# Perceiver block: the half-exchanged third chunk of each absorbed query written by TensorE

## The diff under test

TensorE writes the chunks to four half banks instead of three: the first holds chunk 2 with its halves exchanged (two products of 64 columns of weights, one for each half of the partitions), and chunks 0, 1, 2 follow. Read from the second half bank on, PSUM holds chunks 0, 1, 2 for the cosines; read from the first on, it holds the turned chunk 2, and chunks 0 and 1. The sine table is laid out by the host in the order of chunks 2, 1, 0, so that one VectorE instruction of 768 columns makes all sine products. GpSimd adds them chunk by chunk, in reversed order, with three instructions of 256 columns where there were two of 384. The counts of the semaphores follow.

```diff
--- before.py
+++ after.py
@@ -492,10 +492,10 @@
             def query_sum(h):
 
                 if 0 <= h < XH:
-                    pool.wait_ge(qrot_done, 5 * (h + 1))
-                    for x in range(2):
-                        part = slice(x * QC * TOK // 2, (x + 1) * QC * TOK // 2)
-                        nc.gpsimd.tensor_tensor(qrope[:, h % 4, part], qrope[:, h % 4, part], qrot[:, h % 2, part],
+                    pool.wait_ge(qrot_done, 2 * (h + 1))
+                    for c in range(QC):
+                        part, turned = slice(c * TOK, (c + 1) * TOK), slice((QC - 1 - c) * TOK, (QC - c) * TOK)
+                        nc.gpsimd.tensor_tensor(qrope[:, h % 4, part], qrope[:, h % 4, part], qrot[:, h % 2, turned],
                                                 ALU.add).then_inc(qrope_done, 1)
 
             for p in range(STEPS):
@@ -636,9 +636,9 @@
                             pe.wait_ge(qhk_copied, XH // 2)
                             pe.wait_ge(qfac_done, 1)
                         if j == 2:
-                            pe.wait_ge(qrot_done, 5 * (XH - 1))
+                            pe.wait_ge(qrot_done, 2 * (XH - 1))
                         if j == 4:
-                            pe.wait_ge(qrot_done, 5 * XH)
+                            pe.wait_ge(qrot_done, 2 * XH)
                     if j % 2 == 0:
                         wait(pe, row_copied, 4 * row + j // 2 - 2)
                     o = bank(score_bank(s) + j % 2)
@@ -701,17 +701,21 @@
                     if h % WQG == 0:
                         pe.wait_ge(wkcq_in[h // WQG], 16)
                     pe.wait_ge(qhk_copied, h // 2 + 1)
-                    wait(pe, qrot_done, 5 * (h - 1))
+                    wait(pe, qrot_done, 2 * (h - 1))
+                    wk = wkcq_sb[:, h // WQG % 2, h % WQG, :]
+                    o = (2 + h % 2 * 2) * 512
                     for c in range(QC):
-                        o = (2 + h % 2 * 2) * 512 + c * TOK
-                        last = nc.tensor.matmul(ps[:, o:o + TOK], wkcq_sb[:, h // WQG % 2, h % WQG, c * 128:(c + 1) * 128],
-                                                qhk[:, h, :], start=True, stop=True)
+                        nc.tensor.matmul(ps[:, o + (c + 1) * TOK:o + (c + 2) * TOK], wk[:, c * 128:(c + 1) * 128],
+                                         qhk[:, h, :], start=True, stop=True)
+                    for a, b in ((0, 64), (64, 0)):
+                        last = nc.tensor.matmul(ps[a:a + 64, o:o + TOK], wk[:, 256 + b:256 + b + 64], qhk[:, h, :],
+                                                start=True, stop=True)
                     last.then_inc(qbig_done, 1)
                 h = p - 5
                 if h % 2 == 0 and 0 <= h < XH:
                     if h % (XH // 2) == 0:
                         pe.wait_ge(wqr_in[h // (XH // 2)], 32)
-                    pe.wait_ge(qrope_done, 2 * (h + 2))
+                    pe.wait_ge(qrope_done, 3 * (h + 2))
                     wait(pe, qpart_done, h - 1)
                     for c in range(QC):
                         for a in range(2):
@@ -1300,16 +1304,12 @@
                         dve.wait_ge(qtab_in, 32)
                     dve.wait_ge(qbig_done, h + 1)
                     wait(dve, qr_done, h - 3)
-                    wait(dve, qrope_done, 2 * (h - 1))
+                    wait(dve, qrope_done, 3 * (h - 1))
                     o = (2 + h % 2 * 2) * 512
-                    nc.vector.tensor_tensor(qrope[:, h % 4], ps[:, o:o + QC * TOK], qcos_sb[:, :], ALU.mult)\
+                    nc.vector.tensor_tensor(qrope[:, h % 4], ps[:, o + TOK:o + (QC + 1) * TOK], qcos_sb[:, :], ALU.mult)\
                         .then_inc(qrot_done, 1)
-                    for a, b in ((0, 1), (1, 0)):
-                        nc.vector.tensor_tensor(qrot[:, h % 2, a * TOK:(a + 1) * TOK], ps[:, o + b * TOK:o + (b + 1) * TOK],
-                                                qsin_sb[:, a * TOK:(a + 1) * TOK], ALU.mult).then_inc(qrot_done, 1)
-                    for a, b in ((0, 64), (64, 0)):
-                        nc.vector.tensor_tensor(qrot[a:a + 64, h % 2, 2 * TOK:], ps[b:b + 64, o + 2 * TOK:o + 3 * TOK],
-                                                qsin_sb[b:b + 64, 2 * TOK:], ALU.mult).then_inc(qrot_done, 1)
+                    nc.vector.tensor_tensor(qrot[:, h % 2], ps[:, o:o + QC * TOK], qsin_sb[:, :], ALU.mult)\
+                        .then_inc(qrot_done, 1)
                 if p - 2 in KEY_STEP:
                     n = KEY_STEP.index(p - 2)
                     dve.wait_ge(kmul_done, 2 * n + 2)
@@ -1531,8 +1531,7 @@
     cos, sin = _rotation(TOK, DCQ)
     sin = np.concatenate([-sin[:, :half], sin[:, half:]], axis=1)
     qcos = cos[:, order].T.reshape(QC, 128, TOK)
-    qsin = sin[:, order].T.reshape(QC, 128, TOK).copy()
-    qsin[2] = np.concatenate([qsin[2, 64:], qsin[2, :64]])
+    qsin = sin[:, order].T.reshape(QC, 128, TOK)
     kc, ks = _rotation(KEYS, DC)
     ks = np.concatenate([-ks[:, :DC // 2], ks[:, DC // 2:]], axis=1)
     ac, as_ = _rotation(TOK, ROT)
@@ -1543,7 +1542,7 @@
     laid = {
         "ctxT": np.asarray(ctx_512)[0].T,
         "kcos": kc.T, "ksin": ks.T,
-        "qcos": qcos.transpose(1, 0, 2).reshape(128, -1), "qsin": qsin.transpose(1, 0, 2).reshape(128, -1),
+        "qcos": qcos.transpose(1, 0, 2).reshape(128, -1), "qsin": qsin[::-1].transpose(1, 0, 2).reshape(128, -1),
         "wq": wq.reshape(DK, 128, XH // 4, 4 * HK).transpose(2, 1, 0, 3),
         "wkcq": np.asarray(L0_xattn_w_kc_q)[:, :, order].transpose(1, 0, 2),
         "wqr": np.asarray(L0_xattn_W_qr)[:, order, :].reshape(XH // 2, 2, QC, 128, RR).transpose(3, 1, 0, 2, 4).reshape(128, 2, -1, RR),
```

## The program it belongs to

```python
q_hk = (hidden_q @ Wq.T).reshape(Bv, Sv, H, K)            # 16 heads of 128
q_big = jnp.einsum('bshk,hkq->bshq', q_hk, w_kc_q)        # the absorbed query, 384 wide
q_big = _apply_rope(q_big, sin_q[None, :, None, :], cos_q[None, :, None, :])
...
q_r = jnp.einsum('bshq,hqr->bhsr', q_big, W_qr)           # 64 wide
k_r = jnp.einsum('bld,hdr->bhlr', kv_r, W_kr)
scores = jnp.einsum('bhsr,bhlr->bhsl', q_r, k_r)

def _rotate_half(x):
    half = x.shape[-1] // 2
    return jnp.concatenate([-x[..., half:], x[..., :half]], axis=-1)
def _apply_rope(x, sin, cos):
    return x * cos + _rotate_half(x) * sin
```

## The kernel as it stood

| | |
|---|---|
| time, median of 3 runs | 564.34 us (562.43 to 564.46) |
| span of the profiled execution | 564.2 us |
| busy: TensorE, VectorE, ScalarE, GpSimd | 528.2, 468.4, 366.0, 159.0 us |
| first absorbed-query product (L707) starts | 18.5 us |
| TensorE busy from 22 to 40 us, granted clock there | 15.80 us of 18.00, 0.91 |
| first score product (L647) starts | 88.15 us |
| last pair's product L718 starts | 92.34 us |

### Profiler output for the unedited kernel

One profiled execution on the slowest core, in us unless ns is written; L12 is line 12 of the kernel. 1 busy time (PEld: TensorE's weight loads), 2 busy tenths in 40 slices (PEclk: granted clock), 3 DMA queues, 4 the chain that ended last, 5 costly groups with the idle time before them and its releaser, 6 DMA issues.

```text
span 564.2 us, 10021 instructions
## 1 busy us (share of the span) xinstructions
PE 528.2 (94%) x3799; PEld 353.0 (63%) x3803; DVE 468.4 (83%) x708; ACT 366.0 (65%) x447; POOL 159.0 (28%) x202
## 2 busy tenths in 40 slices
PE   7899976799999999999999999999997998999996
PEld 3767643366666666666667666766676784455443
DVE  3566997999989999999999999999996447478686
ACT  2125433888788688688688787787786444886441
POOL 2378965101202202202202202202000001496501
PEclk9989999999999999999999999999998998999999
DMA  8979468399999999999999999999999997500001
GB/s 314 345 259 288 156 116 220 87 200 196 198 195 200 202 197 203 208 209 212 203 204 195 203 204 194 198 210 195 204 198 178 226 416 305 238 1 1 1 0 38
DMA packets 287806, 107.41 MB, mean 190 GB/s; under 512 B 276896, under 2 KB 277920, under 8 KB 286368
## 3 DMA queue, kind: packets, MB, share of 16 engines
q1 hardware_dynamic: 287776, 107.01, 87.6%
HBM read 37.26 MB, written 0.52 MB: 67 GB/s over the span
## 4 chain that ended last, share of the span: by engine, by line
PE 57%; DVE 17%; POOL 8%; DMA 6%; issue 6%; ACT 4%; SPq 0%; ACTq 0%; DVEq 0%; POOLq 0%
PE ps L665 15%; PE ps L667 8%; PE ps L647 7%; PE ps L649 7%; PE ps L648 7%; DMA pT<-split 6%; POOL qrope L498 5%; DVE rows L1273 4%; DVE split L1255 3%; PE ps L767 3%; POOL keys L509 2%; POOL stage L510 1%; PE ps L876 1%; PE ps L615 1%; PE ps L617 1%
## 5 line engine op out<-in xcount | busy, mean ns | idle before, releaser
L665 PE MATMUL ps<-pT,VH 128*128 128x256 f16 x1024 | 196.6, 274 | 2.1 <-DMA pT<-split 2.0
L667 PE MATMUL ps<-pT,VL 128*128 128x128 f16 x1024 | 183.3, 220 | 0.0
L1273 DVE TENSOR_SCALAR_CACHE_REDUCE rows<-ps,qback 128x1024 f32<-128x1024 f32 x128 | 163.5, 1280 | 16.0 <-PE ps L649 15.9
L1033 ACT ACTIVATE split<-rows,rz 128x2048 f16<-128x2048 f32 x64 | 124.7, 1994 | 67.8 <-DVE rz L1221 67.7
L1255 DVE SCALAR_TENSOR_TENSOR split<-rows,rz,split 128x2048 f16<-128x2048 f32 x64 | 150.3, 2350 | 1.3 <-issue 1.2
L1019 ACT ACTIVATE rows<-rows,negm 128x2048 f32<-128x2048 f32 x64 | 127.2, 1987 | 0.2 <-DVE negm L1278 0.2
L665 PEld LDWEIGHTS ps<-pT,VH 128*128 128x128 f16 x1024 | 100.5, 98 | 42.6 <-DMA pT<-split 4.8
L667 PEld LDWEIGHTS ps<-pT,VL 128*128 128x128 f16 x1024 | 100.6, 98 | 27.5
L528 POOL TENSOR_TENSOR ctx_c<-acc 128x128 f32<-128x128 f32 x32 | 24.7, 772 | 296.8 <-ACT acc L1008 296.8
L647 PE MATMUL ps<-KH,qcur 128*128 128x512 f16 x256 | 97.1, 379 | 3.3 <-DVE rows L1273 3.3
L649 PE MATMUL ps<-KH,qcur 128*128 128x512 f16 x256 | 97.0, 379 | 0.0
(11 more groups left out here) (175 smaller groups left out, 638.3 us busy)
## 6 DMA issues: line engine op xcount, KB each, us to landing
w_sb<-w SPq DMA_DIRECT2D x3, 2816.0 KB, 15.6
wq_sb<-wq SPq DMA_DIRECT2D x4, 1024.0 KB, 7.3
wo_sb<-wo SPq DMA_DIRECT2D x16, 256.0 KB, 4.2
wkcq_sb<-wkcq SPq DMA_DIRECT2D x4, 768.0 KB, 10.3
keys<-ctxT SPq DMA_DIRECT2D x8, 256.0 KB, 7.1
stage<-ctxT SPq DMA_DIRECT2D x16, 128.0 KB, 9.0
stage<-kcos SPq DMA_DIRECT2D x8, 256.0 KB, 9.0
stage<-ksin SPq DMA_DIRECT2D x8, 256.0 KB, 9.5
```

The lines of the kernel that those rows point to most:

```text
L665: nc.tensor.matmul(bank(6 + r % 2, 0, 256), VH[:, 4 * b + k, :], p.rearrange("p x q -> p (x q)"), start=(b == 0 and k == 0), stop=False)
L667: last = nc.tensor.matmul(bank(6 + r % 2, 0, 128), VL[:, 4 * b + k, :], p[:, 0, :], start=False, stop=(b == 7 and k == 3))
L1033: nc.scalar.activation(split[:, split_slot(r, half), :, 0, :], rows[:, k, half * 2048:(half + 1) * 2048].rearrange("p (b k) -> p b k", k=1 ...
L1273: nc.vector.tensor_scalar(rows[:, k, c * 1024:(c + 1) * 1024], ps[:, score_bank(s) * 512:(score_bank(s) + 2) * 512], qback[:, r // 2:r // ...
```

## Timing with the edit

Change in run time: -0.38%.

The changed kernel takes 561.9 us (median of 22 runs, 559.88 to 564.43), the kernel before in the same jobs 563.72 us (22 runs). The ratio is 0.9962, with a 95% interval of 0.9944 to 0.9979: about 2.1 us faster, 1.2 to 3.2. The prediction was 566.0 us, slower by 1.7 us, with a range from 562.8 to 568.8. It stood on 564.34 us for the kernel before, the median of three runs; with all 22 that is 563.72 us, so 0.6 us of the 4.1 us between forecast and result is the starting point.

What follows compares the result with a forecast made beforehand. The prologue was held bound by TensorE from 40 to 58 us and by VectorE from 66.5 us. Early pairs cost 4.5 us, the late stretch gained 2.8: 564.3 + 1.7, about 566.0 us, between 562.8 and 568.8.

Steps and rivals of the forecast that it cites:

- both terms: Prologue: a late gain of 2.8 us net from 66.5 us on, and early pairs' cost of 4.5 us before it.
- its way to the other side: Prologue: first twelve heads find more gaps, late VectorE saving of 3.8 us comes through, kernel takes 561 us; no separate chance.
- VectorE's saving: Prologue sine products: one 768-column instruction replaces four small ones, 25.4 to 15.2 us, 10.2 us less, 0.64 per head.
- The price of a pair: TensorE in the prologue: the turned chunk adds four instructions at 0.135 us, 0.54 us a head, 8.7 us in all.
- GpSimd's price: Prologue sums: same elements in 48 instructions for 32, some tenths of a microsecond per head; GpSimd not full.
- What the early pairs would cost: TensorE before 66.5 us: twelve heads' pairs add 6.5 us, of which 2 us fall into gaps before 40 us.
- The idle time that VectorE caused late: From 66.5 to 92 us: 5 us of TensorE's 6.7 us idle time gone, against 2.2 us for the last four heads' pairs.
- the supposed floor of 1.7 us: From 66.5 to 92 us: TensorE idle time held to remain, put down to the last sums and ScalarE's copies.
- the late term: From 66.5 to 92 us: 5 us of idle time gone less 2.2 us of pairs, a net gain of 2.8 us.
- the early one: Before 66.5 us: pairs of twelve heads cost 6.5 us less 2 us in gaps, 4.5 us.

## Looking back

### Why the time came out below the prediction

The main cause of the measured outcome: the last heads of the prologue were bound by VectorE, and with the shorter sine product that stretch became 4.8 us shorter, the new TensorE pairs of its own four heads included, while the pairs of the twelve heads ahead of it cost 3.4 us (both at full clock). The kernel took 0.9962 of the time before (0.9944 to 0.9979). With the sine product alone put back to four instructions the kernel took 565.5 us, 1.0006 of the time before, and the whole gain was gone. The prediction had both terms, but the first too small (2.8 us) and the second too large (4.5 us), and so the wrong sign of a small difference. It named as its way to the other side that the early heads find more gaps, which they did, and that six heads' saving of 3.8 us then comes through; it gave "faster by over 0.5%" 0.12 and "within 0.5%" 0.55, and the measured 0.4% lies in the second.

**VectorE's saving was right.** It was to be 10.2 us, from 25.4 to 15.2; the sine products took 15.1 us after. A VectorE product of 768 columns from PSUM takes 0.95 us with the cosines as with the sines. By busy time this saves 0.64 us a head. Where VectorE has no gap it is worth more: from the start of a head's cosine product to the start of the next other instruction it is 2.54 us before (61.47 to 64.01) and 1.74 after (61.03 to 62.77).

**The price of a pair was nearly right.** It was to be 0.54 us a head, from 13.0 us for the 96 instructions of the form (0.135 each); twelve of these were slowed by half clock in that execution (2.35 us for 1.51), and a second execution without it has 12.1 us (0.126). The plain query product of two heads (L696) stands in every second step. From one to the next, where TensorE is full before and after, two pairs more take 9.53 us for 8.52 (41.24 - 31.71 for 39.45 - 30.93, steps 6 to 8): 0.50 us each. The first two heads stand back to back, and there it is 0.73 us each (22.81 - 15.21 = 7.60 us for 20.93 - 14.79 = 6.14, steps 2 to 4).

**GpSimd's price was right.** "Some tenths of a microsecond per head" was 1.4 us for sixteen, 39.6 for 38.2. How long the three sums of a head take depends more on what VectorE does beside them. In the changed kernel, from the timeline of GpSimd and VectorE:

```profile
22.66 0.68 DVE L1317 TENSOR_TENSOR keys<-keys,stage 128x512 f32<-128x512 f32 x1
...
22.82 2.48 POOL L498 TENSOR_TENSOR qrope<-qrope,qrot 128x256 f32<-128x256 f32 x3 [8.96 <-DVE qrot L1311]
...
27.72 2.10 POOL L498 TENSOR_TENSOR qrope<-qrope,qrot 128x256 f32<-128x256 f32 x3
...
28.46 0.96 DVE L1309 TENSOR_TENSOR qrope<-ps,qcos_sb 128x768 f32<-128x768 f32 x1 [3.38 <-POOL qrope L498]
```

The three that begin beside the key sum, which reads two tiles of SBUF, take 2.48 us. The three of the other head, with VectorE idle and then at the products that read PSUM and one tile of SBUF, take 2.10 us. The difference lies in one instruction: the first sum, 0.5 us of it beside the key sum, takes 1.11 us; the other two of that head, beside cosine and sine products, and the one beside an idle VectorE take 0.72 or 0.73 us each. The Trainium skill, "SBUF — State Buffer", section "Who interferes with whom", states just this: a VectorE instruction with two SBUF inputs contends with a GpSimd instruction that reads SBUF, one with a single SBUF input does not. The trace agrees, with 0.38 us.

**What the early pairs would cost was sized too high: the first step that failed.** The pairs of twelve heads ahead of 66.5 us were to cost 6.5 us, less 2 us that fall into gaps, so 4.5 us. Measured from the first query product to that of step 14 it is 3.4 us: 59.23 (70.06 - 10.83) for 55.86 (66.27 - 10.41) in the execution of before at full clock. The gaps took more than 2 us. Between the query products of steps 4 and 6 the kernel before waited 2.2 us for GpSimd's sums of head 1, and the changed kernel, which does not wait there, is faster by 1.1 us, with two pairs more (8.90 us for 10.00). Between steps 12 and 14 it had a gap of 0.95 us, and there two pairs cost nothing (9.53 us for 9.57). In that execution the gap stands here:

```profile
64.83 1.52 PE L718 MATMUL ps<-qrope,wqr_sb 128*64 128x256 f32 x12 [0.95 <-issue]
```

Putting the pairs of heads 0 to 5 alone into the kernel before moved its last pair's product by 0.8 us only. Without any pairs the changed kernel has this early part in 55.7 us, as before (55.9): VectorE's saving gives next to nothing there.

**The idle time that VectorE caused late was sized too low: the step that turned the sign.** The stretch from 66.5 to 92 us was to take 2.2 us of pairs and give back 5 of its 6.7 us of idle time, a net of 2.8; the rest was held to be last sums and ScalarE's copies. Measured from the query product of step 14 to the last pair's product, in the profile of before (68.06 to 92.34 us, 24.3 us long):

```profile
68.06:92.34 24.28, 17.31 (x91) 10.81 (x89) 23.71 (x40) 7.63 (x25) 16.80 (x15) 1.00 0.57 109
```

The columns are length, TensorE matmul, TensorE weight load, VectorE, ScalarE, GpSimd, granted clock, DMA share and GB/s. VectorE is busy for 23.7 of 24.3 us, and TensorE is idle for 7.0. In the changed kernel the same work, with four heads' pairs more, takes 19.5 us with 0.5 us of TensorE idle and VectorE busy for 15.5:

```profile
70.06:89.55 19.49, 19.01 (x107) 11.78 (x105) 15.49 (x18) 7.52 (x25) 16.40 (x21) 1.00 0.70 146
```

So the net was 4.8 us. The 0.5 us that stayed are TensorE's wait for a copy of ScalarE (0.48 us ahead of L731 before and of L735 after), the one part of the supposed floor of 1.7 us that was there. The waits put down to the sums were VectorE's as well: GpSimd began each late sum when VectorE's last small product had ended, and had itself waited for it, four times 1.7 us and the last time 0.7. In the trace of the kernel before (timeline):

```profile
86.17 0.88 DVE L1311 TENSOR_TENSOR qrot<-ps,qsin_sb 64x256 f32<-64x256 f32 x2
...
87.12 2.52 POOL L498 TENSOR_TENSOR qrope<-qrope,qrot 128x384 f32<-128x384 f32 x2 [1.66 <-DVE qrot L1311]
...
89.39 0.87 DVE L1311 TENSOR_TENSOR qrot<-ps,qsin_sb 64x256 f32<-64x256 f32 x2
...
90.34 1.95 POOL L498 TENSOR_TENSOR qrope<-qrope,qrot 128x384 f32<-128x384 f32 x2 [0.70 <-DVE qrot L1311]
...
92.33 1.06 PEld L718 LDWEIGHTS ps<-qrope,wqr_sb 128*64 128x64 f32 x12 [1.92 <-POOL qrope L498]
```

TensorE's last wait names GpSimd, GpSimd's names VectorE. VectorE had 23.7 us of work in the stretch before and 15.5 after. Five heads at 0.64 us are 3.2 of these 8.2 us. Of the rest the larger part is work that moved out of the stretch: before, VectorE came to it behind, with the rest of head 10's sine products (1.4 us), one key sum (0.7 us) and a whole split of keys (1.5 us) to do, where the changed kernel has only the last 0.5 us of that split left. What remains is mostly shorter key splits (1.49 and 1.59 us before, 1.21 and 0.74 after) and 0.9 us less of attention's score rows at the end of the stretch. With the late term at 4.8 us and the early one as predicted, 4.5 us, the sum would have been -0.3 us, with both as measured it is -1.4 us.

**The sum.** By the time from the first query product (L696) to the last pair's product (L718 before, L722 after): 80.2 us before, 78.7 after, 73.7 with VectorE's saving and no pairs (a kernel that rotates wrongly, with instructions of the same sizes). So VectorE gave 6.5 us, 6.3 of them in the late stretch, and the pairs took back 5.0, 3.5 early and 1.5 late. The whole times point the same way: 0.9962 of before with the change, 0.9875 without the pairs. With four sine instructions in the last six heads alone the kernel took 0.9988 of the time before, with four in the first ten alone 0.9955, so the late heads carry the gain.

**What the clock and GpSimd had to do with it.** The first profile of before had 1.6 us of half clock in the prologue, which the changed kernel's had not, and it would be easy to call that a gain from the filled gap. It is not: a second execution of the kernel before had the same wait and no half clock. Among executions with a mean granted clock of 0.997 the changed kernel takes 560.7 us (6 of them), the kernel before 562.6 and 562.9 us (5 and 6, in two other jobs); these are means. In the second of those jobs the changed kernel with four sine instructions in the first ten heads takes 560.8 us (5). The gain of about 2 us is there at equal clock. The three sums instead of two were not tried alone; they stayed in when the sine product alone was put back, and that kernel was no faster than before.

**What stays open.** The time from the first query product to the last pair's accounts for 1.4 us and the whole time shows 2.1, within its interval of 1.2 to 3.2. The five variants differ from before in the same direction: each whole time came out lower than that stretch says, by 0.6 to 2.2 us, most where the sine product alone was put back (2.5 us longer in the stretch, 0.3 in the whole time). Part of that is the clock that each execution happened to get: at a mean granted clock of 0.997 this variant takes 563.7 us and the kernel before in the same job 562.6 us. The traces show a candidate behind the prologue, TensorE's wait for the attention weights that a DMA brings. Before, and after:

```profile
L665 PE MATMUL ps<-pT,VH 128*128 128x256 f16 x1024 | 196.6, 274 | 2.1 <-DMA pT<-split 2.0
L665 PE MATMUL ps<-pT,VH 128*128 128x256 f16 x1024 | 196.4, 274 | 0.7 <-DMA pT<-split 0.7
```

The second execution of before has 2.2 us there, four of the variants 0.2 to 0.9 us, and the one without pairs 2.7 us. No experiment changed this wait alone, so its share in the gain is not shown; it is nothing that VectorE's shorter product does by itself, as the variant with that product put back has 0.2 us.

### What to carry to other kernels

Where an engine is idle in a stretch and the waits name different releasers, follow each releaser's own wait before splitting the idle time: here the sums that seemed to set a floor were themselves waiting for VectorE, and of 7.0 us of idle time 0.5 us, behind a copy, was left. Work that is added to an engine is free only in its gaps, and the gaps are to be counted one by one in the place where each falls; one early wait of 2.2 us and one gap of 1 us took what had been put at 2 us. When the sum is the difference of two terms of 3 to 5 us, each of them off by one to two, the forecast has no sign, and the range should be as wide as the terms' errors together.

### What the runs showed of the hardware

Two TensorE products of 64 columns that go to different halves of the partitions run beside each other. In the trace of the changed kernel the two instructions of such a couple (L722) start 7 ns apart and the couples 216 ns apart, as single products of 128 columns do. Twelve such instructions (L718) take 1.44 us from their start to that of the product behind them (29.49 to 30.93 us in the second profile of before), 0.120 us each, against 2.59 us, 0.216 each, for twelve of 128 columns (from 18.48 to 21.07 us in the first). The Trainium skill, "TensorE: Matmul & The Clock Gate", section "Part 3: Packing small matmuls — row/col tiling", says that such small products in different column groups run at the same time; the trace agrees, with a factor of 1.8 for two, the change of shape behind them included.

A change of shape has a price of its own. In the changed kernel, TensorE from 18.77 us on:

```profile
18.77 1.46 PE L708 MATMUL ps<-qhk,wkcq_sb 128*128 128x256 f32 x6
20.16 0.65 PE L711 MATMUL ps<-qhk,wkcq_sb 128*64 128x256 f32 x4
20.74 1.56 PE L708 MATMUL ps<-qhk,wkcq_sb 128*128 128x256 f32 x6
22.23 0.65 PE L711 MATMUL ps<-qhk,wkcq_sb 128*64 128x256 f32 x4
```

Two heads take 4.04 us (18.77 to 22.81) for 2.59 before. Two couples at 0.216 us would add 0.43 us a head, and 0.73 are added, so the changes from 128 to 64 columns and back cost some 0.3 us a head. Ahead of the L711 groups the weight load is idle with nothing to wait for, 5.3 us over sixteen heads.
